# Two more probability tiles transposed by DMA, and the work around the first and the last tiles of a gated cross-attention reordered

### Which function is being tuned?

```python
def cross_attention(q, kv, Wq, Wcq, Wckv, Wqr, Wkr, Wo):      # q: layernorm(x), 4 x 512 x 512; kv: 4 x 64 x 128
    q_big = einsum('bshk,hkq->bshq', (q @ Wq.T).reshape(b, s, 16, 128), Wcq)
    kv_rope = kv * cos + rotate_half(kv) * sin
    q_r = einsum('bshq,hqr->bhsr', q_big, Wqr)
    k_r = einsum('bld,hdr->bhlr', kv_rope, Wkr)
    attn = softmax(einsum('bhsr,bhlr->bhsl', q_r, k_r))
    ctx_c = einsum('bhsl,bld->bhsd', attn, kv_rope)
    return einsum('bhsd,hkd->bshk', ctx_c, Wckv).reshape(b, s, 2048) @ Wo.T

def bit_linear(x, w, b):
    gamma_x = clip(max(abs(x), axis=-1), 1e-05, None)
    x_dq = clip(round(x * 127 / gamma_x), -128, 127) * gamma_x / 127
    gamma_w = clip(mean(abs(w)), 1e-05, None)
    w_dq = clip(round(w / gamma_w), -1, 1) * gamma_w
    return x_dq @ w_dq.T + b

x = x + tanh(g_xattn) * cross_attention(layernorm(x), ctx_512, ...)
h = layernorm(x)
x = x + tanh(g_ffn) * bit_linear(silu(bit_linear(h, gate_w, gate_b)) * bit_linear(h, val_w, val_b), out_w, out_b)
```

### Which lines change?

- Tiles 0 and 1 join TURNED: their probabilities are split by ScalarE and VectorE and transposed by DMA. The low part of tile 0 is made in the middle of tile 1's maxima.
- The last value products (j = 6 and 7) come after both halves of the scores of tiles 0 and 1 on TensorE. Their splits on ScalarE and VectorE, and the sums of the first two weight tiles, are moved with respect to the exponential.
- The biases are no longer divided by the weight scale (unit is gone); the columns that multiply them are multiplied by the inverse scales instead, with one more small GpSimd operation for each tile. The split of the biases runs in tiles 11 and 12 instead of 14 and after 15, and their load is issued one tile earlier.
- From tile 14 on, clips and ternary parts are reordered: clip(14, 0) ahead of the exponential's sum, clip(14, 1) and both halves of tile 15 later, the last behind the low parts of the probabilities. Statistics of the first two feed-forward tiles are spread over tiles 14 and its end.
- The rows of feed-forward tile 0 are transposed inside the loop of tile 15; the first val products wait only for the ternary pieces that they read.
- The ring of woT buffers is laid out anew (the condition in wo_copy becomes the table RECYCLED).

```diff
@@ -55,7 +55,8 @@
 MATS = (GATE, OUT, VAL)
-TURNED = (2, 3, 12, 13)
+TURNED = (0, 1, 2, 3, 12, 13)
+RECYCLED = {10: 2, 11: 2, 12: 8, 13: 8, 14: 10, 15: 10}
@@ -96,7 +97,7 @@
         W_sb = raf[:, 4096:8192].rearrange("p (h n) -> p h n", h=H)
-        woT = [raf[:, i:i + 512] for i in 2 * (8192, 8704, 0, 512, 1024, 1536) + (0, 512, 8192, 8704)]
+        woT = [raf[:, i:i + 512] for i in (8192, 8704, *range(0, 4096, 512), 8192, 8704, 2048, 2560, 3072, 3584)]
@@ -125,7 +126,7 @@
         xqT = raf[:, 4736:5376].bitcast(BF16).rearrange("p (s m n) -> p s m n", s=2, m=DM + 1)
-        rcol = xqr[:, :, D:D + P].rearrange("p s (g k) -> p s g k", g=4)
+        rcol = xqr[:, :, D:D + P].rearrange("p s (m g k) -> p s m g k", m=2, g=2)
         xm = xn
@@ -334,6 +334,13 @@
+            def turn_xq(t, s):
+                sp.wait_ge(f_xq, t + 1)
+                if old(t, 2):
+                    sp.wait_ge(f_v, NC * t - NC)
+                sp.wait_ge(f_r, 6 * t + 6)
+                sp.dma_start_transpose(out=xqT[:, s, :, :], in_=xqr[:, s, :]).then_inc(l_xT[s], 16)
+
             load_sums(0)
@@ -347,11 +354,15 @@
                             turn_terns(t - 1, i)
+                        if t == NT - 1 and i == 0:
+                            turn_xq(0, 0)
+                if t == 1:
+                    turn_parts(0)
                 if t + 1 < NM * TB:
                     load_sums(t + 1)
-                if t - 1 in TURNED:
+                if t > 1 and t - 1 in TURNED:
                     turn_parts(t - 1)
-                if t == NM * TB - 1:
+                if t == NM * TB - 2:
                     sp.wait_ge(a_pv, NT // 2)
@@ -424,12 +427,13 @@
             def attend(t, s):
-                if t < NT - 2:
+                if t < NT - 2 and t != 1:
                     rstd(t + 2, s)
+                if t == 0:
+                    rstd(3, 1)
                 if t == NT - 2:
...
                     rstd2(0, 0)
-                    rstd2(1, 1)
                 pool.wait_ge(a_rec, t + 1)
@@ -444,14 +448,14 @@
                     pool.wait_ge(l_xT[s], 16 * i)
+                pool.tensor_tensor(rest[:, 0, :], gam[:, 2, 0:2], am[:, s, 2:3].to_broadcast((P, 2)), ALU.mult).then_inc(f_r, 1)
                 for k in range(3):
-                    left = am[:, s, 2:3] if k == 0 else rest[:, s, k - 1:k]
-                    pool.tensor_tensor(rcol[:, s, :, k:9:3], left.unsqueeze(2).to_broadcast((P, 4, 3)),
-                                       ones[:, 0:12].rearrange("p (g n) -> p g n", g=4), ALU.mult).then_inc(f_r, 1)
+                    pool.wait_ge(f_r, 6 * t + 2 * k + 1)
+                    pool.tensor_tensor(rcol[:, s, :, :, k:9:3], rest[:, k, :].unsqueeze(2).unsqueeze(3).to_broadcast((P, 2, 2, 3)),
+                                       ones[:, 0:12].rearrange("p (m g n) -> p m g n", m=2, g=2), ALU.mult).then_inc(f_r, 1)
                     if k < 2:
-                        pool.wait_ge(f_r, 5 * t + 2 * k + 1)
-                        pool.tensor_tensor(rest[:, s, k:k + 1], left, rcol[:, s, 0, k:k + 1], ALU.subtract).then_inc(f_r, 1)
-                        pool.wait_ge(f_r, 5 * t + 2 * k + 2)
+                        pool.wait_ge(f_r, 6 * t + 2 * k + 2)
+                        pool.tensor_tensor(rest[:, k + 1, :], rest[:, k, :], rcol[:, s, :, 0, k], ALU.subtract).then_inc(f_r, 1)
@@ -462,6 +466,7 @@
                 if t == NT - 2:
+                    rstd2(1, 1)
                     inverse_rows(0, 0, 0)
@@ -638,9 +643,8 @@
                     act.wait_ge(l_b, 64)
-                    act.wait_ge(s_unit, 3)
-                    act.activation(bias, bias, ACT.Copy, scale=unit[:, :]).then_inc(s_b0, 1)
-                act.wait_ge(s_b0, n + 1)
+                else:
+                    act.wait_ge(s_b0, 1)
                 act.activation(bias16, bias, ACT.Copy).then_inc(s_b16, 1)
@@ -652,42 +656,46 @@
                     x_high(2, 0)
-                if t == 1:
-                    v_high_part(NJ - 1, 1)
-                if t and t < NM * TB:
+                if 1 < t < NM * TB:
                     sums(t, s)
...
                     prob_high(t - 1, 1 - s)
+                if t == 1:
+                    unit_sum(0, GATE, 1, 1)
+                if t == NT - 1:
+                    x_integers(0, 0, 0)
+                act.wait_ge(a_sub, t + 1)
+                act.activation(prob[:, s, :], prob[:, s, :], ACT.Exp, scale=scl[:, 2:3]).then_inc(a_exp, 1)
                 if t == NT - 1:
                     tern(t - 1, 1)
-                act.wait_ge(a_sub, t + 1)
-                act.activation(prob[:, s, :], prob[:, s, :], ACT.Exp, scale=scl[:, 2:3]).then_inc(a_exp, 1)
                 if t == 0:
-                    v_high_part(NJ - 1, 0)
+                    v_high_part(NJ - 2, 1)
+                if t == 1:
+                    v_high_part(NJ - 1, 1)
                 if t < NT - 2:
...
                 if t == 0:
-                    sums(0, 0)
-                if t == NT - 2:
-                    bias_part(0)
-                if t >= TB:
+                    v_high_part(NJ - 1, 0)
+                    unit_sum(0, GATE, 0, 0)
+                if t == 1:
+                    sums(1, 1)
+                if t in (NM * TB - 1, NM * TB):
+                    bias_part(t - NM * TB + 1)
+                if TB <= t < NT - 1:
                     tern(t, 0)
...
                         tern(t, 1)
-                if t == NT - 2:
-                    x_integers(0, 0, 0)
             v_high_part(NJ - 2, 0)
-            v_high_part(NJ - 2, 1)
             for t in range(NT):
                 attend(t, t % 2)
-            bias_part(1)
             prob_high(NT - 1, 1)
+            act.activation(spare_act[:, :], ones[:, 0:1], ACT.Silu)
+            tern(NT - 1, 0)
+            x_integers(1, 1, 0)
             tern(NT - 1, 1)
-            act.activation(spare_act[:, :], ones[:, 0:1], ACT.Silu)
-            x_integers(1, 1, 0)
@@ -916,6 +924,8 @@
                     pe.wait_ge(a_x1, t - 1)
+                if t == 0:
+                    pe.wait_ge(v_low, 2 * NJ)
                 if t in TURNED:
@@ -941,9 +951,9 @@
                     turn_x(2)
+                scores(t, s, b, 1)
                 if t < 2:
                     values(NJ - 2 + t, 1)
-                scores(t, s, b, 1)
                 if t == 0:
@@ -990,13 +1000,13 @@
                 bias_rows(t, s, h, i)
-                if not old(t, 1) and h == 0:
-                    for k in range(2):
-                        pe.wait_ge(l_t[k], 16 * (NT - TB))
                 if old(t, 1) or h:
...
                 for c in range(2 * h, 2 * h + 2):
+                    if not old(t, 1):
+                        for k in range(2):
+                            pe.wait_ge(l_t[k], 16 * (NT - 2 * TB + c + 1))
                     product(s, c, val_bank(c), wvT).then_inc(f_v, 1)
@@ -1234,26 +1244,26 @@
                             x_low(2, 0)
-                        if t < NT - 2:
+                            prob_low(0, 0)
+                        if t < NT - 2 and t != 1:
                             stats(t + 2, s)
+                        if t == 0:
+                            stats(3, 1)
                         elif t == NT - 2:
                             dve.wait_ge(a_xn, NT)
-                            for k in range(2):
-                                for part in range(3):
-                                    x_stats(k, k, part)
-                        if t == 0:
-                            v_low_part(NJ - 2, 1)
-                        if t == 1:
-                            v_low_part(NJ - 1, 1)
+                            for part in range(3):
+                                x_stats(0, 0, part)
                 dve.wait_ge(a_max, 2 * t + 2)
...
                                   smax[:, s, :].unsqueeze(2).to_broadcast((P, H, L)), ALU.subtract).then_inc(a_sub, 1)
-                if t:
+                if t > 1:
                     prob_low(t - 1, 1 - s)
-                if TB <= t < NT - 2:
+                if TB <= t < NT - 1:
                     clip(t, 0)
+                if t == NT - 1:
+                    clip(t - 1, 1)
                 dve.wait_ge(a_exp, t + 1)
@@ -1261,18 +1271,21 @@
                 if t == 0:
+                    v_low_part(NJ - 2, 1)
                     v_low_part(NJ - 1, 0)
+                if t == 1:
+                    v_low_part(NJ - 1, 1)
                 if 0 < t < NT - 2:
                     x_part_low(t + 2)
-                if t >= NT - 2:
-                    clip(t, 0)
                 if t == NT - 2:
+                    for part in range(3):
+                        x_stats(1, 1, part)
                     for part in range(5):
                         x_norm(0, 0, part)
-                if t >= TB:
+                if TB <= t < NT - 2:
                     clip(t, 1)
-                if t == NT - 1:
-                    bias_rest(0)
+                if t in (NM * TB - 1, NM * TB):
```

(19 more changed lines are left out.)

### Where does the old version spend its time?

How to read it: one execution, slowest core, us unless ns; L and a number is a source line. 1 busy time by engine, 2 the same in 40 slices (tenths; PEclk the granted TensorE clock), 3 DMA queues, 4 the chain that set the end, 5 groups by cost and what they waited for, 6 DMA issues and landing times.

```text
span 480.7 us, 7115 instructions
## 1 busy us (share of the span) xinstructions
PE 463.6 (96%) x2344; PEld 229.8 (48%) x2358; DVE 394.8 (82%) x730; ACT 299.4 (62%) x429; POOL 123.4 (26%) x183
## 2 busy tenths in 40 slices
PE   7998999999799999999999998999999999999996
PEld 7776784433344444544554443344444444444442
DVE  2388687656868999999999998999998989888783
ACT  3665997655754888888866766544555544555440
POOL 0000000002222222222333231234544444443510
PEclk9999999999999999999999999999999999999999
DMA  9997000047566999999969854142443344433424
GB/s 264 336 391 301 1 0 1 0 164 278 184 207 174 230 268 226 288 241 240 259 155 210 184 149 76 37 80 57 96 100 79 81 94 91 93 82 80 101 68 109
DMA packets 120381, 73.00 MB, mean 152 GB/s; under 512 B 96160, under 2 KB 102816, under 8 KB 119840
## 3 DMA queue, kind: packets, MB, share of 16 engines
q1 hardware_dynamic: 119520, 72.31, 57.8%
q10 hardware_dynamic: 832, 0.33, 0.3%
HBM read 45.61 MB, written 4.19 MB: 104 GB/s over the span
## 4 chain that ended last, share of the span: by engine, by line
PE 57%; DVE 26%; ACT 10%; issue 4%; DMA 2%; POOL 1%; ACTq 0%; DVEq 0%; POOLq 0%
PE B L986 21%; PE B L1011 10%; DVE RA L1176 7%; PE B L870 5%; PE B L839 4%; ACT RA L603 3%; PE B L897 3%; PE B L925 3%; DVE ssum L1258 3%; DVE RA L1168 3%; PE B L978 2%; ACT RA L610 2%; DVE smax L1230 1%; PE B L781 1%; PE B L762 1%
## 5 line engine op out<-in xcount | busy, mean ns | idle before, releaser
L986 PE MATMUL B<-GA,RA 128*128 128x512 bf16 x512 | 116.2, 380 | 0.0
L925 PE MATMUL B<-VA,RA 128*128 128x512 f16 x384 | 85.5, 379 | 2.4 <-DVE RA L1168 2.4
L897 PE MATMUL B<-GA,RA 128*128 128x512 f16 x384 | 86.2, 379 | 1.1 <-DVE RA L1251 1.1
L986 PEld LDWEIGHTS B<-GA,RA 128*128 128x128 bf16 x512 | 47.5, 98 | 59.9 <-issue 7.3
L711 ACT ACTIVATE GA<-B,unscale 128x512 f32<-128x512 f32 x64 | 43.1, 685 | 34.3 <-PE B L986 30.6
L897 PEld LDWEIGHTS B<-GA,RA 128*128 128x128 f16 x384 | 37.1, 98 | 48.2 <-issue 5.0
L925 PEld LDWEIGHTS B<-VA,RA 128*128 128x128 f16 x384 | 37.4, 98 | 45.9 <-issue 3.4
L1011 PE MATMUL B<-VA 128*128 128x512 bf16 x242 | 56.8, 379 | 1.8 <-DMA VA<-VA 1.0
L1323 DVE SCALAR_TENSOR_TENSOR VA<-B,unscale,GA 128x512 f32<-128x512 f32 x64 | 47.0, 746 | 13.2 <-PE B L986 10.8
L435 POOL TENSOR_TENSOR RA<-RA,rsum 128x1024 f32<-128x1024 f32 x16 | 36.2, 2262 | 82.6 <-DVE rsum L1262 82.6
L1011 PEld LDWEIGHTS B<-VA 128*128 128x128 bf16 x256 | 25.0, 98 | 31.5 <-DVE XA L1371 1.5
(11 more groups left out here) (138 smaller groups left out, 689.1 us busy)
## 6 DMA issues: line engine op xcount, KB each, us to landing
RA<-L_ffn_gate_w SPq DMA_DIRECT2D x16, 512.0 KB, 4.6
RA<-L_ffn_out_w SPq DMA_DIRECT2D x16, 512.0 KB, 4.7
RA<-L_ffn_val_w SPq DMA_DIRECT2D x16, 512.0 KB, 4.8
VA<-L_xattn_Wq SPq DMA_DIRECT2D x4, 1024.0 KB, 12.7
XA<-L_xattn_Wo SPq DMA_DIRECT2D x4, 1024.0 KB, 13.6
XA<-x SPq DMA_DIRECT2D x4, 1024.0 KB, 9.6
out<-XA SPq DMA_DIRECT2D x16, 256.0 KB, 2.2
VA<-L_xattn_w_kc_q SPq DMA_DIRECT2D x4, 384.0 KB, 5.0
```

The lines of the kernel that those rows point to most:

```text
L897: mm = pe.matmul(B01[:, half, :], xnT[:, s, xp, m, :], GA[:, gp, m, b, 512 * half:512 * half + 512], start=(n == 0), stop=(n == 3 * DM - 1))
L925: mm = pe.matmul(B45[s][:, :], probT[:, s, pp, j, :], VA[:, b, vp, j, :], start=(j == 0 and n == 0), stop=(j == NJ - 1 and n == 2))
L986: mm = pe.matmul(bank, xqT[:, s, m, :], w[:, c // 2, 2 * (c % 2):2 * (c % 2) + 2, :, m, :], start=(first and m == 0), stop=(not first and ...
```

### How fast was the old version?

| | before |
|---|---|
| median of 3 runs | 482.33 us (481.79 to 482.45) |
| profiled execution | 482.51 us, span 480.7 us |
| TensorE matmul (PE) busy | 463.6 us, 96% |
| VectorE (DVE) busy | 394.8 us, 82% |
| ScalarE (ACT) busy | 299.4 us, 62% |
| GpSimd (POOL) busy | 123.4 us, 26% |
| attention loop | from 105.6 us to 297.2 us of the span |

### What was expected?

Softmax loops feed TensorE; from tile 4 to the boundary the waits chain through VectorE. 2.4 - 1.3 + 1.2 = 2.3 us, less 0.1 us for GpSimd: 482.3 - 2.2 = 480.1 us, range 477.8 to 482.7.

### Did it help?

The edit cost 0.81% of the run time.

The change made the kernel slower: 485.21 us (median of 5 runs, 484.76 to 487.65) against 482.01 us (5 runs, 481.79 to 482.45) on the same chip, a ratio of 1.0081 with a 95% interval of 1.0062 to 1.0099.

What follows compares the result with a forecast made beforehand.

Steps and rivals of the forecast that it cites:

- The lead at the last mix is the lead at the end: Behind the last mix: no term; the 2.3 us summed there, less 0.1 us for GpSimd, was taken off the whole time.
- its way to the other side: Second mix stalls over 4.4 us, bias work costs 2.5 us, last ternary parts hold the forward loop: 484 us; slower 0.11.
- The clock: Whole kernel: the forecast states no term for TensorE's clock and gives it no size.
- The start gains 4.4 us and gives back about 2: First tiles: two turns off TensorE, tile 0's softmax under last values, 4.4 us; late sums return 2 before second mix.
- The bias work costs 1.3 us up to the mix of tile 14, net: Tiles 11 to 14: bias split costs VectorE 2.5 us; moved clip 0.8, dropped small operations 0.5; mix 1.3 us later.
- 1.2 us come back before the last mix: Tile 14 to last mix: two bias operations and a clip gone, tile 15's turn later; 1.2 of 1.62 us back.
- 0.1 us goes to one more small GpSimd operation for each tile: GpSimd, every tile: a sixth small operation costs 0.1 us in total.

### Why was the prediction wrong?

The main cause of the slowdown is the load of the output bias. It is issued by SyncE behind the transpose of the last ternary part (the weights of the feed-forward layer rounded to -1, 0 and 1). On ScalarE the change put three things between the last probabilities and that part: the load of the table for Silu, the other ternary part of tile 15, and the integer rows of feed-forward tile 1. So the load was issued at 296.28 us instead of 293.62 us, while everything around it came 2.4 us earlier; VectorE, whose first feed-forward work is to scale this bias, sat idle for 4.5 us, TensorE for 2.47 us behind it, and the next 16 products took 5.31 us instead of 3.63 us. With this load alone issued ahead of the last ternary transposes, the changed kernel took 480.13 us instead of 485.21 us (0.9971 of the kernel before, 0.9956 to 0.9987); with the load alone issued late in the kernel before, that kernel took 487.21 us instead of 482.13 us. With the last ternary part alone put back ahead of the integer rows, the changed kernel still took 485.11 us: that took away 0.69 of the 5.04 us by which the load was later against the last mix. What the table and the other ternary part cost by themselves was not tried.

The prediction was 480.1 us, a gain of 2.2 us. Step by step:

- *The lead at the last mix is the lead at the end.* This step failed. The sum ended at the last mix (2.3 us forecast, less 0.1 us for small GpSimd operations; 2.38 us measured) and had no term for what stands behind it. From there to the third feed-forward tile 4.6 us were lost, of which 4.5 are found: 2.47 us idle, 1.68 us of slow clock, 0.35 us of a later wait. The prediction named, as its way to the other side, that the last ternary parts might hold the rows of tile 1; those parts were indeed what held, but through another transfer issued behind them, the load of the output bias, and through VectorE; TensorE never waited for the transposed rows of tile 1. Its time of 484 us was near the measured one for partly the wrong reasons, as it also counted a loss at the start that did not come.
- *The clock.* The prediction took full clock throughout, without saying so, as the kernel before shows it. This failed too: the changed kernel had a mean granted clock of 0.992 to 0.996 in its five runs, and the one fall in the profile cost 1.68 us. The Trainium skill says of this (TensorE: Matmul & The Clock Gate, "What's actually happening"): "the default state is throttled, and activity releases the throttle". The profile agrees: 0.50 granted behind 2.47 us of idle, and back at full clock (1.00) around 308 us, under steady matmuls.
- *The start gains 4.4 us and gives back about 2.* The prediction counted two turns (transposes on TensorE) and the waits for the subtraction and for the probabilities of tile 1 as gone, and expected the late weight sums to hold the second mix for about 2 us. The return was right: ScalarE waited 2.67 and 1.60 us for weight pieces, and the second mix waited 1.80 us. The gain was not: the wait for the subtraction of tile 1 did not go, it grew from 0.79 to 1.72 us, and the transposed x of tile 3 came late as well (1.52 us). Waits were 5.0 us where 2.8 us had been, about as much as the two turns (2.2 us) had taken. The lead at tile 4 was 1.0 us and not 2.4 us, and 0.8 us of it was there before the first scores. There TensorE had waited 0.83 us for a value's low part before and waits no more; the new order of the woT buffers is the likely reason, which was not tested.
- *The bias work costs 1.3 us up to the mix of tile 14, net.* Too high. The mechanism was there: with two operations of 1.27 us more on VectorE, where it had no idle, the lead went from 1.01 us at the scores of tile 4 to 0.04 us at the scores of tile 14 and to -0.48 us at the mix of tile 12 behind them. But the wait of 0.81 us before the mix of tile 14, which the kernel before had, went as well, and behind that mix the lead was 0.70 us: 0.3 us were lost, not 1.3.
- *1.2 us come back before the last mix.* Undersized: from there to the last mix 1.68 us came back, as the wait of 1.62 us before the last mix went entirely.
- *0.1 us goes to one more small GpSimd operation for each tile.* GpSimd was busy for 1.9 us more, and no run shows what that cost.

So the total at the last mix was right by luck, because two errors cancelled: the start was put 1.4 us too high, and what lies between tile 4 and the last mix 1.6 us too low (-0.2 us forecast with the GpSimd term, 1.37 us measured). That the kernel with the early load takes 480.13 us, the forecast time, rests on the same cancelling; against its own 482.05 us before, it gained 1.9 us and not 2.2.

### What carries over to other kernels?

A DMA queue that is issued in program order makes every small load wait for whatever its predecessors wait for. When work on another engine is moved later, look through the issuing engine for what stands behind its transfers, also for constants that nobody thinks of as part of the chain, and issue those first. A sum of gains must be carried past the last event that the change touches: here 2.4 us of lead were real, and lost within 9 us. An engine that is late in its first work of a stage shows it at several places in turn; shaving the first wait (2.47 to 1.55 us) brought nothing that can be told from the spread of the runs, removing the cause brought 5 us. Here the load could hold so much only because VectorE's program has the scaling of the bias ahead of all its other feed-forward work; moving that operation later was not tried.

### What did the runs show of the hardware?

- A fall of the clock cost 1.68 us on top of the 2.47 us of idle behind which it came: 16 products of 512 columns took 5.31 us with a granted clock of 0.50 for some 3.4 us, and 3.63 us at full clock. But it did not come with every idle. In the profiled executions, behind 2.47 and 2.46 us it fell, behind 2.31 us in one kernel and behind 1.52 to 1.80 us at the start of the changed kernel it did not, and behind 1.89 us it fell in one kernel (where 1.55 and 1.01 us of idle lay just before) and not in another (where 2.31 and 0.48 us did). Nor did it come at the same point: in the changed kernel the matmuls had run at full clock for about 1.3 us again before it fell; in the kernel before with the late load alone it fell while TensorE still idled (granted clock 0.87 from 304 to 305, matmuls again at 305.12).
- Executions of the same kernel differ in this. In the kernel before with the late load alone the mean clock was 0.996 in three runs and 1.000 in one, and that one was not the fastest (487.01 us of 486.47 to 488.12). What sets a run's time beyond the idles that all its runs share is left open.
- The load of the output bias, 2 KB that are read once for each of 128 partitions (256 KB written), took 3.8 and 4.1 us from issue to landing in the two kernels and 3.3 to 3.8 us in the four others, not much less than a weight piece of 512 KB (medians of 4.3 to 5.0 us). The Trainium skill puts a fixed cost of about 2.0 us on a DMA of the GpSimd path (DMA: Bandwidth & Descriptors, "Anatomy of one DMA"). This load is issued by SyncE, and the traces show 3.3 to 4.1 us for it, data included.
- A transpose by DMA took up to 6.0 us from issue to landing in tile 3, beside weight loads, where the median of the 13 in the loop is 3.1 us; before, the longest was 4.3 us.
